# Dense experts: three PSUM banks in turn for the down products, turned gates in the bank of the totals turned back

**Profiler page.** One profiled execution on the slowest core, in us unless ns is written; L12 is line 12 of the kernel. 1 busy time (PEld: TensorE's weight loads), 2 busy tenths in 40 slices (PEclk: granted clock), 3 DMA queues, 4 the chain that ended last, 5 costly groups with the idle time before them and its releaser, 6 DMA issues. The chain is left out here.

```text
span 2181.5 us, 55530 instructions
## 1 busy us (share of the span) xinstructions
PE 1492.4 (68%) x23457; PEld 974.7 (45%) x23457; DVE 1199.8 (55%) x2418; ACT 946.8 (43%) x1715; POOL 595.5 (27%) x591
## 2 busy tenths in 40 slices
PE   2799996897899960302304588888746538888883
PEld 2433333345333340100103477777636437777773
DVE  5753336655633357488887554444462456444444
ACT  2566663333666633325124244444323424444441
POOL 0100000001000000000004777754443077777442
PEclk8899997996999965555555799999968759999997
DMA  1322210001232200000000455444367115555444
GB/s 42 80 63 78 75 53 21 1 1 42 72 87 69 78 14 0 0 0 0 0 0 25 127 156 156 155 154 150 98 157 156 24 57 163 157 156 157 152 144 149
DMA packets 109209, 178.38 MB, mean 82 GB/s; under 512 B 38074, under 2 KB 66490, under 8 KB 108450
## 3 DMA queue, kind: packets, MB, share of 16 engines
q1 hardware_dynamic: 91682, 156.85, 25.6%
q0 software_dynamic: 17280, 17.99, 2.5%
HBM read 150.06 MB, written 24.70 MB: 80 GB/s over the span
## 5 line engine op out<-in xcount | busy, mean ns | idle before, releaser
L1295 PE MATMUL ffn_up_ps<-ffn_turned,ffn_weights 64*64 64x256 f32 (+1 forms) x6816 | 454.4, 368 | 90.1 <-ACT ffn_turned L1355 86.0
L1407 DVE TENSOR_TENSOR ffn_hidden<-ffn_silu,ffn_up_ps 128x512 f32<-128x512 f32 (+1 forms) x426 | 274.0, 643 | 365.5 <-ACT ffn_silu L1374 352.7
L892 POOL DMA_INDIRECT slots<-ffn_rows,ffn_slot x256 | 255.8, 999 | 533.1 <-DVE ffn_slot L1005 386.0
L1374 ACT ACTIVATE ffn_silu<-ffn_up_ps 128x512 f32<-128x512 f32 (+1 forms) x426 | 239.4, 562 | 334.1 <-PE ffn_up_ps L1295 334.1
L746 ACT ACTIVATE ffn_hidden<-ffn_up_ps,ffn_b 128x512 f32<-128x512 f32 x512 | 310.3, 689 | 156.5 <-PE ffn_up_ps L638 156.4
L1295 PEld LDWEIGHTS ffn_up_ps<-ffn_turned,ffn_weights 64*64 64x64 f32 x6816 | 262.6, 134 | 154.4 <-ACT ffn_turned L1355 105.3
L1265 POOL DMA_INDIRECT results<-ffn_yout,ffn_xin x284 | 271.9, 957 | 209.0 <-DVE ffn_yout L1393 139.8
L638 PE MATMUL ffn_up_ps<-ffn_T,ffn_up_w 64*64 64x512 f32 x2048 | 253.7, 598 | 6.2 <-ACT ffn_hidden L746 6.2
L662 PE MATMUL ffn_y_ps<-ffn_hidden,ffn_down 64*64 64x512 f32 x2048 | 251.0, 601 | 6.2 <-DVE ffn_gated L530 5.8
L1310 PE MATMUL ffn_y_ps<-ffn_hidden,ffn_weights 64*64 64x128 f32 x5680 | 206.2, 269 | 0.0
L1310 PEld LDWEIGHTS ffn_y_ps<-ffn_hidden,ffn_weights 64*64 64x64 f32 x5680 | 179.5, 133 | 35.9 <-DVE ffn_hidden L1407 0.4
(11 more groups left out here) (415 smaller groups left out, 2081.7 us busy)
## 6 DMA issues: line engine op xcount, KB each, us to landing
ffn_weights<-in_ffn_weights SPq DMA_DIRECT2D x142, 544.0 KB
ffn_gates<-gate_rows SPq DMA_DIRECT2D x128, 256.0 KB
ffn_xin<-slots SPq DMA_DIRECT2D x142, 66.0 KB
sht_mix<-in_sht_weights SPq DMA_DIRECT2D x8, 1024.0 KB, 8.4
results<-ffn_yout,ffn_xin POOLq DMA_INDIRECT x284, 2.7
slots<-ffn_rows,ffn_slot POOLq DMA_INDIRECT x256
D<-results SPq DMA_DIRECT2D x16, 256.0 KB, 5.6
ffn_second<-results SPq DMA_DIRECT2D x16, 256.0 KB, 6.2
```

Source lines behind the costliest of these rows:

```text
L892: nc.gpsimd.indirect_dma_start(k.slots, bass.IndirectOffsetOnAxis(slot[c][:, tile:tile + 1], 0), rows[c][:, tile, :], None).then_inc(row_s ...
L1295: last = nc.tensor.matmul(up_ps[w][n % 2][out, at - first:at - first + width], weights[inputs, b % WEIGHTS, square * CH:(square + 1) * CH] ...
L1374: nc.scalar.activation(silu[:, n % 2, 0:end - first], up_ps[0][n % 2][:, 0:end - first], ACT.Silu).then_inc(silu_done, 1)
L1407: nc.vector.tensor_tensor(hidden[:, b % 2, first:end], silu[:, n % 2, 0:end - first], up_ps[1][n % 2][:, 0:end - first], ALU.mult).then_in ...
```

**Timings so far.**

| | us |
|---|---|
| median of three runs | 2196.26 |
| lowest and highest run | 2189.0, 2198.67 |
| profiled execution, its own time | 2183.37 |
| span of the profile | 2181.5 |
| TensorE matmuls busy | 1492.4 (68% of the span) |
| VectorE busy | 1199.8 (55%) |
| ScalarE busy | 946.8 (43%) |
| GpSimd busy | 595.5 (27%) |
| busy in 200 to 260 us (inside `ffn0`): TensorE, VectorE, ScalarE | 60.00, 21.60, 39.65 |
| busy in 600 to 700 us (inside `ffn1`): TensorE, VectorE, ScalarE | 100.00, 36.14, 65.98 |

**Task.**

```python
logits = xt @ Wr + br
probs = jax.nn.softmax(logits, axis=-1)
top_p, top_idx = jax.lax.top_k(probs, TOP_K)
weights = top_p / top_p.sum(axis=-1, keepdims=True)
mu = xt.mean(axis=-1, keepdims=True)
var = ((xt - mu) ** 2).mean(axis=-1, keepdims=True)
xn = (xt - mu) * jax.lax.rsqrt(var + LN_EPS)
xe = xn[None, :, :] * ln_g[:, None, :] + ln_b[:, None, :]
h = jax.nn.gelu(jnp.einsum('end,edh->enh', xe, W1) + b1[:, None, :], approximate=False)
y = jnp.einsum('enh,ehd->end', h, W2) + b2[:, None, :]
y_tok = jnp.transpose(y, (1, 0, 2))
sel = jnp.take_along_axis(y_tok, top_idx[:, :, None], axis=1)
out = (weights[:, :, None] * sel).sum(axis=1)
```

**Change tried.** The down products get three banks in turn: pair number m of the stage uses banks 2m and 2m+1 modulo 3. Its first down step waits only until the first of the two weighings of the pair before is done, and not until both are. The third bank is the one that the turned gates had; they go into `out_ps` instead, and three waits keep that bank apart: the first turning of gates waits for the bias sums to be read, the second for the first addition to X, and the turning back of the first two totals waits for the copies of the gates. The whole diff:

```diff
@@ -417,6 +417,7 @@
     UNITS = 4
     GATES = 3
+    BANKS = 3
@@ -446,8 +447,8 @@
         up_ps = [ps(f"up_ps{i}") for i in range(UNITS)]
-        y_ps = [ps(f"y_ps{i}") for i in (0, 1)]
-        out_ps, gate_ps = ps("out_ps"), ps("gate_ps")
+        y_ps = [ps(f"y_ps{i}") for i in range(BANKS)]
+        out_ps = ps("out_ps")
@@ -527,7 +528,7 @@
                     target = total[:, :] if e == 0 else gated[:, half, :]
-                    nc.vector.scalar_tensor_tensor(target, y_ps[half][:, :], b2[:, e:e + 1],
+                    nc.vector.scalar_tensor_tensor(target, y_ps[(2 * n + half) % BANKS][:, :], b2[:, e:e + 1],
                                                    gates[:, n % GATES, half, :], ALU.add, ALU.mult).then_inc(y_gated, 1)
@@ -643,10 +644,12 @@
             def turn_gates(quarters):
                 pe.wait_ge(vec, k.at[f"gates{quarters[-1]}"])
                 if quarters[0] > 0:
-                    pe.wait_ge(gates_copied, 1)
+                    pe.wait_ge(x_added, 1)
+                else:
+                    pe.wait_ge(vec, k.at["b1"])
                 ordered = r.ordered[:, :, :, :, :].rearrange("p g h e i -> p (g h e i)")
                 for q in quarters:
-                    last = nc.tensor.transpose(gate_ps[:, q * P:(q + 1) * P], ordered[:, q * P:(q + 1) * P],
+                    last = nc.tensor.transpose(out_ps[:, q * P:(q + 1) * P], ordered[:, q * P:(q + 1) * P],
                                                k.ident[:, :])
@@ -654,12 +657,13 @@
                 pe.wait_ge(hidden_done, UNITS * (at + 1))
-                if c == 0 and at > 0:
-                    pe.wait_ge(y_gated, 2 * (PAIRS * g + p))
+                first = 2 * (PAIRS * g + p)
+                if c == 0 and first + 2 > BANKS:
+                    pe.wait_ge(y_gated, first + 2 - BANKS)
                 for square in (2 * c, 2 * c + 1):
                     for half, inputs in halves_of:
                         for th, out in halves_of:
-                            last = nc.tensor.matmul(y_ps[half][out, :], down[inputs, p, square, :],
+                            last = nc.tensor.matmul(y_ps[(first + half) % BANKS][out, :], down[inputs, p, square, :],
@@ -668,6 +672,8 @@
                 if g > 0:
                     pe.wait_ge(x_added, g)
+                if g < 2:
+                    pe.wait_ge(gates_copied, g + 1)
                 for i in range(GROUP):
@@ -718,7 +724,7 @@
                 act.wait_ge(gates_turned, which)
-                nc.scalar.copy(rows_sb[:, columns], gate_ps[:, columns]).then_inc(gates_copied, 1)
+                nc.scalar.copy(rows_sb[:, columns], out_ps[:, columns]).then_inc(gates_copied, 1)
```

**Effect.** The kernel now needs 0.65% less time.

| | before | after |
|---|---|---|
| median, us | 2189.81 (10 runs) | 2177.83 (10 runs) |
| lowest to highest, us | 2185.4 to 2198.67 | 2168.01 to 2187.05 |
| ratio after / before | | 0.9935, 95% interval 0.9911 to 0.9959 |
| span of the profiled execution, us | 2181.5 | 2180.6 |

The medians lie 12.0 us apart. The ratio is that of the means of the ten runs, 2177.4 and 2191.7 us: the changed kernel is 0.65% faster, 14 us, with an interval from 9 to 19 us. The clock of a whole run does not make this gain: the granted share, averaged over the runs, is 0.833 in the ten runs after and 0.833 in the 23 runs of the kernel before that were taken with the experiments. The two profiled spans differ by only 0.9 us, so the gain has to be looked for by stage.

A forecast was written before the change was run, and what follows sets the result against it. The prediction took TensorE to bound the dense stages, with VectorE and ScalarE having slack. Its terms, 11.4 + 1.3 - 0.4 = 12.3 us, all on the path, led from 2196 to 2184 us, 8 times in 10 between 2176 and 2191 us.

The forecast's parts named there:

- 11.4 us for some 60 pairs at 0.19 us: Dense stages, about 30 pairs in each of two: the earlier first down step saves 0.19 us per pair, 11.4 us.
- the price of a pair: First down step of each pair: about 0.17 us waiting for the second weighing, and some 0.02 us for the restart.
- 1.3 us for the second pair of both stages: Second pair of each dense stage, held 2.50 us by late weighings: goes 0.67 us earlier, 1.3 us for both.
- took off 0.4 us: Later turning of the gates: still waits for VectorE and keeps about 0.2 us in each stage, 0.4 us off the gain.
- The step that failed: Base of the forecast time: 2196 us for the kernel before, lowered by 12.3 us to 2184 us.
- the half per cent: Bound for the whole kernel's gain: chances 0.60 faster by over 0.5%, 0.36 within 0.5%, 0.04 slower.
- The way to the other side: First down step: 0.17 us is bank switching or VectorE slips later; time stays 2196 us; within 0.5% had chance 0.36.
- The shared bank for the turned gates: New waits for the bank shared by gates and totals: met when reached, since addition and gate copies lie microseconds ahead.

**Why the prediction named the right mechanism, and what it got wrong.**

**The main cause.** The changed kernel is faster, 2177.83 against 2189.81 us (ratio 0.9935, 0.9911 to 0.9959), because the first down step of a pair of experts is released by the first weighing of the pair before and not by the second. Before, this step started 0.15 us behind the end of the second weighing, some 0.17 us late; after, it starts on TensorE's own beat, and a pair takes 6.87 instead of 7.05 us. With the three banks kept and only the wait put back, the pair took 7.05 us again and the kernel 2193.51 us, ratio 1.001. With the release moved to the end of the first addition, 0.6 us behind the second weighing, the pair took 7.65 us and the kernel 2224.18 us. With two banks and a second weighing of a quarter of the columns (the rest of the odd experts is left out), the pair took 6.87 us as well. The clock is no rival for the timed runs: the mean granted share was 0.833 in the runs after the change and in those before it.

**The terms of the sum.** The prediction gave 11.4 us for some 60 pairs at 0.19 us. In the traces 52 of the 62 distances from a pair to the next shrank by 10.5 us together, by 0.18 us in the plain case; the other ten lie in the start-up of a stage or at the later turning of the gates. So the price of a pair was about right, and fewer pairs paid it. The prediction gave 1.3 us for the second pair of both stages, held until VectorE's late first weighings are done, at 0.67 us each. The idle time there fell from 2.50 to 1.97 us in `ffn0` and from 2.99 to 1.69 us in `ffn1`, and the two distances by 1.7 us together: the release does come 0.67 us earlier, but the first weighing, which waits for the DMA of the gates, itself started 8.27 instead of 8.04 us behind the first down step in `ffn0`, and 7.89 instead of 8.53 us in `ffn1`. The prediction took off 0.4 us, because the later turning of the gates waits for VectorE in any case; that wait grew by 0.2 us in each stage (from 0.50 to 0.73 us in `ffn1`), and these two distances shrank by 0.1 us together. That makes 10.5 + 1.7 + 0.1 = 12.3 us, the forecast sum: too many pairs and too little for the second ones cancelled, which is luck.

From the first down step to the last turning back the two stages together are 13.7 us shorter. The rest, some 1.3 us, lies in six distances of the start-up, which moved by up to 1.7 us either way, and in the ends of the stages, 0.3 us longer together. It reads as granted clock. After 2.99 us of idling in `ffn1` the kernel before took 3.21 us for a down step instead of 1.74, with 0.80 and 0.86 of the clock granted in the two stretches of 5 us there, and it had slow steps between 120 and 125 us as well (0.66); the changed kernel had its slow steps between 105 and 115 us (0.88 and 0.77). No run tested this remainder by itself.

**The step that failed** is the starting point. The prediction took its 12.3 us off the median of three runs, 2196.26 us, and came to 2184 us. Those three runs lie 9.7 us apart, nearly as much as the gain; ten runs of the same kernel have their median at 2189.81 us, 6.5 us lower. Measured from there the 2184 us were a gain of 5.8 us, where the medians show 12.0 us. Three runs are too few for a base here: the time of a run goes with the clock that it is granted, and of 23 runs of the kernel before the fastest, 2179.91 us, had 0.839 and the slowest, 2201.26 us, 0.829. (The clock of the three runs themselves is not on record.) The 2177.83 us lie inside the range of 2176 to 2191 us, near its lower end; with a base 6.5 us too high, that owes something to the width of the range. The change passed the half per cent to which a chance of 0.60 was given. The forecast of the difference (0.56%) was right within the interval; the forecast of the time carried the error of its base.

**The way to the other side** was that the late start is a cost of the banks themselves, or that VectorE slips later when TensorE runs ahead. Neither showed: three banks in turn with the old wait gave nothing, with two banks and an earlier release the late start was gone, and VectorE's weighings start 2.03 us after the start of the down step before them, as they did before the change (2.04 us). The shared bank for the turned gates was said to be free; alone it gave a ratio of 1.0021 (0.9997 to 1.0046).

The Trainium skill, in "Perfetto Trace Analysis", section "Matmuls", says that independent groups of matmuls should rotate through PSUM banks so that the emptying of one overlaps the next group. The traces agree, and show what the overlap hangs on: three banks in turn with the old wait took 2193.51 us, so that rotation pays through the earlier release that it allows and not by itself.

**What to carry to other kernels.**

An engine that the summary shows as 100% busy can still lose time at a wait shorter than the overlap of its pipelined instructions: compare the distances of their starts, step by step, and look at what ends just before each late one. With two result buffers for a pair of results the producer waits for the slower consumer of both; one more buffer, or a consumer that finishes earlier, moves the release, and it pays exactly until the producer is back on its own beat. Before a gain of half a per cent is forecast as a time, look at how far the runs of the base lie apart; the difference is known better than the sum.

**What was not expected of the hardware.**

The head of `ffn0`, up to the first down step, is the same work in all six traced kernels (in four of them the gates are turned into the shared bank), yet that step started at 88.56 us in the kernel before, 98.33 us in the changed one, and 96.43, 96.72, 90.92 and 91.32 us in the four others. The granted clock between 50 and 85 us was 0.66, 0.50, 0.50, 0.50, 0.60 and 0.60 in that order; the kernel with two banks and the shared bank for the gates had 0.50 too, so it does not go with the third bank, and the changed kernel with the later release had 0.60, so it does not go with the shared bank either. The largest difference, 9.8 us, is about 70% of the gain of 13.7 us, and runs of one kernel lie as far apart as 19 us (ten runs after the change). The Trainium skill, in "TensorE: Matmul & The Clock Gate", section "What's actually happening", says that how much work runs at the lower clock varies between runs of one kernel, at less than 1% of a typical span. These traces agree that it varies, on work that did not change; the 9.8 us of this one head are 0.45% of the span. Over whole runs of the kernel before, whose clock lay between 0.829 and 0.839, the times lie 21 us apart, 1.0%.

What the clock does after a short idling of TensorE varied too. In the kernel before, the step after 2.50 us of idling in `ffn0` ran at full pace, and the one after 2.99 us in `ffn1` did not, as TensorE's timeline shows there:

```profile
548.40 3.40 PE L662 MATMUL ffn_y_ps<-ffn_hidden,ffn_down 64*64 64x512 f32 x16 [2.99 <-DVE ffn_gated L530]
551.61 1.90 PE L638 MATMUL ffn_up_ps<-ffn_T,ffn_up_w 64*64 64x512 f32 x16
```

In the changed kernel it was the other way about: the step after 1.97 us of idling in `ffn0` was followed by a step that started 2.12 us later instead of 1.74 (107.50 to 109.62 us), and that one took 3.03 us to the next (112.65 us), while the step after 1.69 us in `ffn1` ran at full pace, 1.74 us.
